# Rounding the rows of a graph convolution in two halves, and entering the product with the first

## What was changed

Both convolutions round their rows in two halves of four node tiles (one bank each), with three new signals: the first half's product is there, its high part, its low part. The adj product enters its first column half with the sources 0 to 3 after the first half's low part, and waits for the second half before source 4. The number of matmuls is the same.

```diff
-        def node_major(bank, features, w, first=True):
-            for st in range(NT):
+        def node_major(bank, features, w, first=True, nodes=range(NT)):
+            for st in nodes:
...
+        first_pe, first_hi, first_lo = (Signal(f"neigh_first_{n}", 2) for n in ("pe", "hi", "lo"))
...
         def pe_trail_neigh(pe, l, layer):
             at.reach(pe, l, (1, 3)[layer])
-            node_major(PT, F1, M[:, 3 + 2 * layer, :]).then_inc(pt.sem, 1)
+            node_major(PT, F1, M[:, 3 + 2 * layer, :], nodes=range(4)).then_inc(first_pe.sem, 1)
+            node_major(PT, F1, M[:, 3 + 2 * layer, :], nodes=range(4, NT)).then_inc(pt.sem, 1)
...
-                if 0 in sources and h == 0:
+                lower, upper = ([st for st in sources if st // 4 == k] for k in range(2))
+                if h == 0 and 0 in lower:
+                    first_lo.reach(pe, l, layer + 1)
+                if lower:
+                    adj_half(PT, N1h, N1l, h, stop=False, sources=lower)
+                if h == 0 and 4 in upper:
                     dt_.reach(pe, l, (2, 3)[layer])
-                if sources:
-                    adj_half(PT, N1h, N1l, h, stop=False, sources=sources)
+                if upper:
+                    adj_half(PT, N1h, N1l, h, stop=False, sources=upper)
...
             if u == 3:
                 if l:
+                    first_pe.reach(act, l, 1)
+                    nc.scalar.activation(flat(N1h[:, 0:4, :]), PS[:, PT, :], ACT.Copy).then_inc(first_hi.sem, 1)
                     pt.reach(act, l, 3)
-                    nc.scalar.activation(flat(N1h[:, :, :]), bank2(PT), ACT.Copy).then_inc(at.sem, 1)
+                    nc.scalar.activation(flat(N1h[:, 4:NT, :]), PS[:, PT + 1, :], ACT.Copy).then_inc(at.sem, 1)
...
             if u == 3:
                 if l:
+                    first_hi.reach(dve, l, 1)
+                    dve_low(flat(N1l[:, 0:4, :]), PS[:, PT, :], flat(N1h[:, 0:4, :])).then_inc(first_lo.sem, 1)
                     at.reach(dve, l, 2)
-                    dve_low(flat(N1l[:, :, :]), bank2(PT), flat(N1h[:, :, :])).then_inc(dt_.sem, 1)
+                    dve_low(flat(N1l[:, 4:NT, :]), PS[:, PT + 1, :], flat(N1h[:, 4:NT, :])).then_inc(dt_.sem, 1)
```

More of the change, by code:

```diff
@@ L814, in act_fill @@
                 if l:
+                    first_pe.reach(act, l, 2)
+                    nc.scalar.activation(flat(N1h[:, 0:4, :]), PS[:, PT, :], ACT.Copy).then_inc(first_hi.sem, 1)
                     pt.reach(act, l, 5)
-                    nc.scalar.activation(flat(N1h[:, :, :]), bank2(PT), ACT.Copy).then_inc(at.sem, 1)
+                    nc.scalar.activation(flat(N1h[:, 4:NT, :]), PS[:, PT + 1, :], ACT.Copy).then_inc(at.sem, 1)
                 if g:
@@ L896, in dve_fill @@
             if l and u == 6:
+                first_hi.reach(dve, l, 2)
+                dve_low(flat(N1l[:, 0:4, :]), PS[:, PT, :], flat(N1h[:, 0:4, :])).then_inc(first_lo.sem, 1)
                 at.reach(dve, l, 4)
-                dve_low(flat(N1l[:, :, :]), bank2(PT), flat(N1h[:, :, :])).then_inc(dt_.sem, 1)
+                dve_low(flat(N1l[:, 4:NT, :]), PS[:, PT + 1, :], flat(N1h[:, 4:NT, :])).then_inc(dt_.sem, 1)
             if l and u == 10:
```

## The computation

```python
def _graph_conv(x, adj, w_loop, w_neigh, b):
    loop = jnp.einsum('bnd,dh->bnh', x, w_loop)
    neigh = jnp.einsum('nm,bmh->bnh', adj, jnp.einsum('bnd,dh->bnh', x, w_neigh))
    return loop + neigh + b
h = jax.nn.relu(_graph_conv(x, adj, w1_loop, w1_neigh, b1))
h = jax.nn.relu(_graph_conv(h, adj, w2_loop, w2_neigh, b2))
return (x + h) * 0.5
```

## Where the time went without the edit

| | |
|---|---|
| time, median of 3 | 1253.66 us (1252.39 to 1253.67) |
| profiled execution | 1253.13 us, span 1251.0 us |
| TensorE busy (PE) | 1090.0 us, 87% |
| VectorE, ScalarE, GpSimd busy | 730.0, 528.2, 362.4 us |
| TensorE busy in 180:300, 300:420, 420:540, 540:660 us (120 us each) | 117.92, 117.68, 116.30, 118.07 us |
| high pass of the products with N1h (256 matmuls) | 106.5 us busy, 12.5 us idle before, ended by VectorE's N1l in 9 cases |
| the same idle time between 165 and 780 us | 7.8 us, 7 cases, longest 2.6 us |
| granted TensorE clock, whole span | 0.939 of full |

### Profiler output for the unedited kernel

How to read it: one execution, slowest core, us unless ns; L and a number is a source line. 1 busy time by engine, 2 the same in 40 slices (tenths; PEclk the granted TensorE clock), 3 DMA queues, 4 the chain that set the end, 5 groups by cost and what they waited for, 6 DMA issues and landing times. The chain is left out here.

```text
span 1251.0 us, 16413 instructions
## 1 busy us (share of the span) xinstructions
PE 1090.0 (87%) x5914; PEld 923.1 (74%) x5914; DVE 730.0 (58%) x1598; ACT 528.2 (42%) x911; POOL 362.4 (29%) x328
## 2 busy tenths in 40 slices
PE   6887999999999999999999799857995658888885
PEld 5666878888788788788888687636882348888885
DVE  6545554644744744735735644136544659999993
ACT  3275333443433433423434422104435246666655
POOL 1101001211301301301300300209003628878985
PEclk9999899999999999999999899988997868889897
DMA  8000000010010010100200100001101320001002
GB/s 255 23 12 1 18 1 1 17 34 0 17 34 0 17 34 0 38 12 0 67 0 0 34 1 17 17 18 68 34 1 67 102 100 2 1 1 35 18 17 68
DMA packets 34681, 36.88 MB, mean 29 GB/s; under 512 B 1309, under 2 KB 29002, under 8 KB 34634
## 3 DMA queue, kind: packets, MB, share of 16 engines
q1 hardware_dynamic: 34512, 36.25, 9.0%
q10 hardware_dynamic: 90, 0.02, 0.0%
q0 software_dynamic: 32, 0.00, 0.0%
HBM read 27.88 MB, written 8.39 MB: 29 GB/s over the span
## 5 line engine op out<-in xcount | busy, mean ns | idle before, releaser
L787 ACT ACTIVATE gate<-PS,cols 128x256 f32<-128x256 f32 (+2 forms) x312 | 155.8, 566 | 208.0 <-PE PS L94 196.8
L1728 PE MATMUL PS<-wh,v 128*128 128x129 f32 x1024 | 137.1, 299 | 14.6 <-DVE xr L1647 11.5
L1728 PEld LDWEIGHTS PS<-wh,v 128*128 128x128 f32 x1024 | 134.1, 215 | 16.0 <-ACT v L1487 13.4
L1571 POOL TENSOR_TENSOR v<-v,PENT 128x1024 f32<-128x1024 f32 x64 | 135.2, 2135 | 19.6 <-DVE v L1630 19.6
L92 PE MATMUL PS<-XSh,WIh 128*128 128x256 f32 (+2 forms) x312 | 116.8, 374 | 16.9 <-DVE XSl L832 7.5
L92 PE MATMUL PS<-ATh,N0h 128*128 128x512 f32 x320 | 127.2, 398 | 0.0
L93 PE MATMUL PS<-ATl,N0h 128*128 128x512 f32 x320 | 125.3, 392 | 0.0
L94 PE MATMUL PS<-ATh,N0l 128*128 128x512 f32 x320 | 125.0, 391 | 0.0
L842 DVE TENSOR_TENSOR IG<-gate 128x256 f32<-128x256 f32 (+2 forms) x48 | 24.0, 499 | 172.5 <-ACT gate L787 172.5
L590 POOL TENSOR_SCALAR VE<-MV 128x8 f32<-128x8 f32 x16 | 6.2, 385 | 389.9 <-DVE MV L532 389.9
L92 PE MATMUL PS<-ATh,N1h 128*128 128x512 f32 x256 | 106.5, 416 | 12.5 <-DVE N1l L869 12.5
(11 more groups left out here) (251 smaller groups left out, 2373.9 us busy)
## 6 DMA issues: line engine op xcount, KB each, us to landing
NAT<-in_adj_dram SPq DMA_DIRECT2D x8, 512.0 KB, 7.8
XL<-in_x_dram SPq DMA_DIRECT2D x8, 512.0 KB, 4.0
XN<-in_x_dram SPq DMA_DIRECT2D x8, 512.0 KB, 3.6
x_dram<-Z SPq DMA_DIRECT2D x8, 512.0 KB, 3.0
XA<-x_dram SPq DMA_DIRECT2D x8, 512.0 KB, 3.2
out_dram<-xo SPq DMA_DIRECT2D x8, 512.0 KB, 3.2
XL<-x_dram SPq DMA_DIRECT2D x4, 512.0 KB, 3.3
XL<-in_adj_dram SPq DMA_DIRECT2D x4, 512.0 KB, 3.2
```

Of the source, the lines that this page charges most:

```text
L787: nc.scalar.activation(gates[g][:, 0:n], PS[:, g, 0:n], ACT.Tanh if g == GATE_G else ACT.Sigmoid, bias=col(C_LSTM + 4 * (p - 1) + g)).then ...
L1571: nc.gpsimd.tensor_tensor(V[j][:, :], V[j][:, :], PENT[:, j, :], ALU.add).then_inc(m_ok.sem, 1)
L1728: mm = nc.tensor.matmul(att(t), V[j][:, t * P:(t + 1) * P], WH[b % NW][:, j, :], start=(j == 0 and t % 3 == 0), stop=(j == NT - 1), skip_g ...
```

## A guess before measuring

TensorE was taken to bound the part where the change acts. Waits of 4.2 (loop), 1.0 (last batch) and 4.0 us (drain) sum to 9.2, against 0.7 us for added instructions and waits; predicted 1245.0 us, range 1241.5 to 1249.5.

## Timing with the edit

Run time went down by 1.0%.

The changed kernel takes 1240.62 us (median of 4, 1239.14 to 1241.2) against 1253.57 us for the kernel before on the same chip: ratio 0.9897, 95% interval 0.988 to 0.9914, so 10.8 to 15.0 us less. The forecast was 1245.0 us with a range of 1241.5 to 1249.5: the direction was right, and the gain is half as large again as the 8.7 us forecast.

The account below looks back on a forecast made before the run.

Parts of the forecast that it names:

- 9.2 us of waits: Waits for N1l before the convolution products: loop 4.2 us, last batch 1.0 us, both drain products 4.0 us.
- Loop, 4.2 us forecast: Six loop products: of TensorE's 0.82 us standing still before each, 0.7 us goes by entering with N1l's first half.
- ScalarE's tanh holds the first rounding: Loop: the tanh keeps ScalarE until 260.02, so the earlier signal for the first half brings nothing.
- half a rounding costs about 0.6 us on ScalarE and 0.65 on VectorE: Loop: estimated cost of a half, from 1.01 us whole on ScalarE and 1.23 us whole on VectorE.
- Last batch (the last graph's stage, ahead of the drain), 1.0 us forecast: The product with 2.6 us of idle time, tied to the same tanh, gains 1.0 us.
- Drain, 4.0 us forecast: Two drain products: half the rounding overlaps the preceding product's second half; some 0.4 of 2.37 us idle stays; 4.0 us for both.
- Overhead, 0.7 us forecast: 16 more instructions on ScalarE and VectorE and one more TensorE wait in each product cost 0.7 us.
- The way to a slower kernel that the prediction gave: Splits cost the LSTM's chain 0.4 us in 16 products, new TensorE stops between halves: 1255 us; slower: 0.03.

## Afterwards

### Why the prediction was right in direction and too small

**Main cause.** The change gains 13.0 us, and the larger part is what it was said to be: TensorE's idle time ahead of the second layer's adj products, which ends when the low part of the rounded rows is there, fell from 12.5 to 3.2 us. With both roundings split but the product entered only when the low part of all rows is there, that idle time was 9.3 us, so 6.1 of the 9.3 us gained come from entering with the first four tiles, 3.2 from the shorter, overlapping rounding instructions. By stretches of three traces each, the change brings 5.1 us in six loop passes, which run at a granted clock of 1.00 in both kernels, and 3.7 us in the drain, 8.8 us in all.

**The part that failed.** The prediction summed 9.2 us of waits less 0.7 us of overhead and let everything behind the drain move forward unchanged: it set nothing for TensorE's clock, and gave no reason. The stretch behind the drain, which has none of the changed instructions, became 3.5 us shorter as well (401.9, 401.8, 402.0 us against 406.3, 403.6, 406.3). That is the clock: the same 1920 matmuls kept TensorE busy for 316.0, 315.9 and 316.0 us against 320.9, 318.1 and 320.8, while its idle time there hardly moved (85.9 us against 85.4 to 85.5). The largest piece is the last product with W1 of the third layer: after an idle time of 3.66 or 3.67 us in both kernels it ran at the full level of 2.4 GHz in three of three traces of the changed kernel (3.0 us), and wholly or partly at 1.2 GHz in three of three of the kernel before (5.5, 4.6, 5.5 us). Just behind it the changed kernel meets 1.2 GHz in its turn and gives a part back; the rest of the 3.5 us builds up in the fourth layer. The remaining 0.7 us lie in the start of the kernel, which varies between 141.1 and 146.1 us in the six traces and has no changed instruction either.

**Luck.** Up to the end of the drain 8.9 us were gained, where the sum gave 8.5. That it fits so well is in part luck: the loop gave 0.9 us more than forecast and the overhead of 0.7 us did not come, while the last batch gave 0.9 us less and the drain 0.3.

**Loop, 4.2 us forecast.** Of each wait of some 0.8 us, 0.7 was to go. It was 5.1: the six waits fell from 5.2 to 0.4 us in all, and a pass takes 90.14 us against 91.00. That ScalarE's tanh holds the first rounding, and that half a rounding costs about 0.6 us on ScalarE and 0.65 on VectorE, was right (measured 0.58 to 0.60 and 0.66 to 0.69 us).

**Last batch (the last graph's stage, ahead of the drain), 1.0 us forecast.** Its wait fell from 2.6 to 1.7 us as said, yet the batch takes 88.3 us as before. The granted clock falls to 1.2 GHz near 700 us in both kernels, for 6.8 us; in that time TensorE is busy for 4.5 us in the kernel before (703.1 to 709.9) and for 6.0 in the changed one (700.8 to 707.6). The earlier stream puts more matmuls into the slow stretch.

**Drain, 4.0 us forecast.** Of each of two waits of 2.37 us, 0.4 was to stay. They became 0.52 us, 3.7 us less. The clock moved too and nearly cancelled: the kernel before ran the start of its second convolution at 1.2 GHz and lost 1.5 us (14.7 us for the product, 13.2 for the first convolution's at full clock). The changed kernel runs that product at full clock, but its clock is low earlier, at the drain's transposes (timeline, then the granted clock of these 5 us, 0.75):

```profile
772.51 1.94 PE L125 MATMUL PS<-ident,HT 128*128 128x128 f32 x8 [2.58 <-DVE Z L916]
774.10 0.78 PE L92 MATMUL PS<-ATh,F0h 128*128 128x512 f32 x1
```

```profile
770.00:775.00 5.00, 2.49 (x10) 0.75 0.27 82
```

In the kernel before the transposes took 1.07 us; to the end of the aggregation's first half the low clock costs 1.6 us (7.98 against 6.39 us). That the 1.5 us are the clock's and not the wait's was shown apart: with the wait of the kernel before left in place and filled with eight unread matmuls, the drain took 55.97 in place of 57.50 us, and the kernel 1251.51 against 1254.75 us. With the first convolution alone split the drain stayed at the full clock and took 54.1 us, against 53.8 with both.

**Overhead, 0.7 us forecast.** None shows: with the second convolution alone split, a loop pass took 91.01 us against 91.00. The way to a slower kernel that the prediction gave, new stops in the LSTM's chain, shows in no loop pass.

**Idle time and the clock.** The Trainium skill's page "TensorE: Matmul & The Clock Gate", in the section on what is actually happening, states that the throttled state is the default and that activity releases it. The traces agree as to direction: the low stretches shown here follow idle time (1.20 and 2.37 us, 3.66 us, 2.58 us). But they also show that the same idle time is followed by either level: in the kernel before, 2.37 us are followed by full clock in the drain's first convolution and by half clock in its second, and in the kernel with the first convolution alone split the same 2.37 us ahead of the second are followed by full clock.

**What stays open.** Why the clock falls at the last W1 product in the one kernel and just behind it in the other was not isolated by a run; that it is the earlier arrival of the same work is argued, not shown. The four variants (one convolution split, the other, both but entered late, the wait filled) gained 1.7 to 5.5 us more than their stretches from the loop to the end of the drain show. A part of that lies behind the drain (403.3 to 404.5 us against a mean of 405.4), a part in the start (141.7 to 144.0 against a mean of 143.9), and 1.3 us are what the executions they were timed against lie above the three traced ones (a median of 1254.75 us against a mean of 1253.44). So the time of a whole variant does not give the worth of its edit: with the first convolution alone split the kernel took 1241.94 us, nearly as little as the change.

### What to carry to other kernels

Where an engine that bounds a stage waits for a two-step rounding between two of its own products, split the rounding at a bank and let the product enter with the first part: the wait shrinks to the first part's latency, and the second part is hidden behind the matmuls of the first. Sum the idle time that ends, but keep a term, of either sign, for TensorE's clock in later stages that have idle time of their own: here it was 3.5 us on a forecast of 8.7. Before trusting a difference in a stage that has no changed instruction, take a second and third trace of both kernels and cut the spans at the same instructions.

### What was not expected of the hardware

Adding work made a kernel faster: eight matmuls that nobody reads, put into 2.37 us of idle time, kept the granted clock at 1.00 there and took 1.5 us off the drain; the kernel as a whole became 3.2 us shorter (0.15 to 0.37%).

Stretches repeat from execution to execution far better than the whole: the drain took 57.49 to 57.51 us in three executions of one kernel and a loop pass 90.99 to 91.02 us, while the spans lay 5.8 us apart.

Splitting an instruction in two cost little on ScalarE: two halves at 0.58 and 0.59 us start 0.48 us apart (260.35 and 260.83), so the second ended 1.07 us after the first began, against 1.01 us for the whole. The Trainium skill's page "ScalarE: Activation LUTs", under what a table load costs, gives 186 ns and 0.833 ns an element for such an instruction and an overlap of about 93 ns between neighbours; for 512 elements that makes an estimate of 613 ns each. The trace's 578 to 598 ns are a little less, and its overlap of 0.10 us agrees.
